# A first row group without GpSimd: ScalarE normalizes, LayerNorm chains are batched, and each tile's h half comes after the next tile's x2 half

### What does this kernel compute?

```
def _cxin_conv(x, a, eps, W, b):
    ax = a @ x
    h = ax + (1.0 + eps[0]) * ax
    for i in range(3):
        h = relu(h @ W[i].T + b[i])
    return h

h = maximum(layernorm(x), 0.0)                 # x: 4096 x 128
out1 = _cxin_conv(h,  adj, eps1, W1, b1)       # adj: 4096 x 4096, f32
out2 = _cxin_conv(x2, adj, eps2, W2, b2)       # x2: 4096 x 128
return x + concatenate((out1, out2), axis=1) @ Wm.T + bm
```

### What does the change do?

GpSimd has no work left. Its low part of x2 goes to VectorE. The normalization becomes a ScalarE activation per block of 128 nodes, relu(x * rstd + shift), with the shift (minus mean times rstd) worked out on VectorE, and the h low part becomes a plain subtraction. The chain from the statistics to 1/std runs over batches of chunks (one, one, two, two, two) instead of one chunk at a time. TensorE does the x2 half of tile t+1 before the h half of tile t. The loads are reordered (the first x2 and x chunks go out from ScalarE's queue), the split of the weights moves, an evacuation after the first tiles of a group moves by one tile, and a few matmuls on zeros are put between the first pieces. The allocations and semaphores that follow from this are left out of the diff.

```diff
-POOL_FROM = 1
-WARM = 8
+WARM = 9
...
+    BATCHES = ((0,), (1,), (2, 3), (4, 5), (6, 7))
+    BATCH_COLS = 2 * KB_TILE
...
-        x_cent = act_full[:, 0, 0:CHUNK]
+        h_full = act_full
...
+        def batch_of(c):
+            return next(n for n, chunks in enumerate(BATCHES) if c in chunks)
+
+        def batch_cols(n):
+            return KB_TILE * len(BATCHES[n])
+
+        def nodes_before(n):
+            return KB_TILE * BATCHES[n][0]
...
-            load_x2(0)
             for t in range(TILES):
+                if t > 0:
+                    load_x2(t)
                 for k, n, early in pieces(t):
                     if t >= RING:
                         sp.wait_ge(adj_lo_done, t - RING + 1)
                     cols = slice(k * ROWS, (k + n) * ROWS)
                     sp.dma_start(adj_raw[:, t % RING, cols], adj_tiles[0, t, :, cols]).then_inc(
                         adj_landed[t % RING] if early is None else early_landed[early], 16)
-                    if t == 0 and k == 0:
-                        load_x(0)
+                for c in {1: (1,), 2: (2, 3), 4: (4, 5), 6: (6, 7)}.get(t, ()):
+                    load_x(c)
                 if t == RING - 1:
                     sp.dma_start(eps_sb[:, :], eps.to_broadcast([P, 2])).then_inc(small_landed, 16)
                     sp.dma_start(bias[:, :], biases).then_inc(small_landed, 16)
                     sp.dma_start(w_raw[:, :], weights_t).then_inc(w_landed, 16)
-                if t + 1 < TILES:
-                    load_x(t + 1)
-                    load_x2(t + 1)
             with sp.Fori(1, GROUPS) as g:
                 for t in range(TILES):
                     load_tile(g, t)
-
-
-        @block.gpsimd
-        def _(pool):
-
-            pool.memset(pool_scratch[:, :], 0.0).then_inc(pool_scratch_set, 1)
-            pool.wait_ge(pool_scratch_set, 1)
-            pool.tensor_tensor(pool_scratch[:, 0:1], pool_scratch[:, 1:2], pool_scratch[:, 2:3], ALU.subtract)
-            for c in range(POOL_FROM, TILES):
-                pool.wait_ge(x2_landed[c % STAGE], 16 * (c // STAGE + 1))
-                pool.wait_ge(x2_hi_done, c + 1)
-                pool.tensor_tensor(chunk(feat_lo, X2, c), x2_raw[:, c % STAGE, :], chunk(feat_hi, X2, c),
-                                   ALU.subtract).then_inc(x2_lo_done, 1)
-
-                per_node = lambda v: v.to_broadcast([P, KB_TILE, P])
-                nodes = lambda v: v.rearrange("p (k d) -> p k d", k=KB_TILE)
-                pool.wait_ge(x_landed[c % STAGE], 16 * (c // STAGE + 1))
-                pool.wait_ge(moments_done, KB_TILE * (c + 1))
-                if c > POOL_FROM:
-                    pool.wait_ge(norm_done, c)
-                pool.tensor_tensor(nodes(x_cent), nodes(x_raw[:, c % STAGE, :]),
-                                   per_node(mean_var[:, c % 2, :, 0:1]), ALU.subtract).then_inc(cent_done, 1)
-                pool.wait_ge(cent_done, c - POOL_FROM + 1)
-                pool.wait_ge(std_step, 4 * c + 4)
-                pool.tensor_tensor(nodes(x_norm[:, :]), nodes(x_cent), per_node(rstd[:, :].rearrange("p (k o) -> p k o", o=1)),
-                                   ALU.mult).then_inc(norm_done, 1)
 
 
         @block.scalar
...
                 act.wait_ge(x2_landed[c % STAGE], 16 * (c // STAGE + 1))
                 act.activation(chunk(feat_hi, X2, c), x2_raw[:, c % STAGE, :], ACT.Copy).then_inc(x2_hi_done, 1)
 
-            def root_of_variance(c):
-                act.wait_ge(variance_done, c + 1)
-                act.activation(root[:, :], variance[:, :], ACT.Sqrt).then_inc(root_done, 1)
+            def root_of_variance(n):
+                act.wait_ge(variance_done, n + 1)
+                cols = slice(0, batch_cols(n))
+                act.activation(root[:, cols], variance[:, cols], ACT.Sqrt).then_inc(root_done, 1)
+
+            def normalize(c):
+
+                n = batch_of(c)
+                first = KB_TILE * BATCHES[n].index(c)
+                act.wait_ge(shift_done, n + 1)
+                if c >= 2:
+                    act.wait_ge(h_lo_done, c - 1)
+                for k in range(KB_TILE):
+                    cols = slice(k * P, (k + 1) * P)
+                    col = slice(first + k, first + k + 1)
+                    last = act.activation(h_full[:, c % 2, cols], x_raw[:, c % STAGE, cols], ACT.Relu,
+                                          scale=rstd[:, n % 2, col], bias=shift[:, n % 2, col])
+                last.then_inc(norm_done, 1)
 
             def split_h(c):
                 act.wait_ge(norm_done, c + 1)
-                act.activation(chunk(feat_hi, H, c), x_norm[:, :], ACT.Relu).then_inc(h_hi_done, 1)
+                act.activation(chunk(feat_hi, H, c), h_full[:, c % 2, :], ACT.Copy).then_inc(h_hi_done, 1)
 
             def take_aggregate(g, b):
 
...
                 act.dma_start(out_t[:, rows(g)], y_sb[:, :]).then_inc(res_in_y_out, 16)
 
 
+            act.dma_start(x2_raw[:, 0, :], x2[:, 0:CHUNK]).then_inc(x2_landed[0], 16)
+            act.dma_start(x_raw[:, 0, :], x[:, 0:CHUNK]).then_inc(x_landed[0], 16)
             act.wait_ge(act_scratch_set, 1)
             act.activation(act_scratch[:, 0:1], act_scratch[:, 1:2], ACT.Sqrt)
             split_x2(0)
-            for t in range(TILES):
-                for n, piece in enumerate(pieces(t)):
+            for n, piece in enumerate(pieces(0)):
+                split_piece(0, *piece)
+                if n == 2:
+                    root_of_variance(0)
+            split_x2(1)
+            split_piece(1, *pieces(1)[0])
+            normalize(0)
+            split_piece(1, *pieces(1)[1])
+            split_h(0)
+            for t in range(2, TILES):
+                split_x2(t)
+                if t in (2, 3, 5, 7):
+                    root_of_variance(batch_of(t - 1))
+                for piece in pieces(t):
                     split_piece(t, *piece)
-                    if t < 2 and n == 1 - t:
-                        root_of_variance(t)
-                if t + 1 < TILES:
-                    split_x2(t + 1)
-                split_h(t)
-                if 1 <= t < TILES - 1:
-                    root_of_variance(t + 1)
-                if t == TILES // 2:
+                normalize(t - 1)
+                split_h(t - 1)
+                if t == 5:
                     act.wait_ge(w_landed, 16)
                     act.activation(w_hi[:, :], w_raw[:, :], ACT.Copy).then_inc(w_hi_done, 1)
+            normalize(TILES - 1)
+            split_h(TILES - 1)
             load_residual(0)
             act.wait_ge(small_landed, 32)
             act.wait_ge(scale_done, 2)
+            act.wait_ge(h_lo_done, TILES - 1)
             with act.Fori(1, GROUPS) as g:
                 for t in range(TILES):
                     split_tile(g, t)
-                    if t == 1:
-                        for b in (X2, H):
-                            take_aggregate(g - 1, b)
+                    if t < 2:
+                        take_aggregate(g - 1, (X2, H)[t])
                     if 3 <= t < 3 + LAYERS:
                         for b in (X2, H):
                             take_layer(g - 1, t - 3, b)
...
                 dve.tensor_tensor(chunk(feat_lo, X2, c), x2_raw[:, c % STAGE, :], chunk(feat_hi, X2, c),
                                   ALU.subtract).then_inc(x2_lo_done, 1)
 
-            def node_stats(c, k):
-                if k == 0:
+            def moments(n):
+
+                for i, c in enumerate(BATCHES[n]):
                     dve.wait_ge(x_landed[c % STAGE], 16 * (c // STAGE + 1))
-                dve.bn_stats(stats[:, k, :], x_raw[:, c % STAGE, k * P:(k + 1) * P]).then_inc(stats_done, 1)
-
-            def variances(c):
-                for k in range(KB_TILE):
-                    dve.wait_ge(stats_done, KB_TILE * c + k + 1)
-                    dve.bn_aggr(mean_var[:, c % 2, k, :], stats[:, k, :]).then_inc(moments_done, 1)
-                dve.wait_ge(moments_done, KB_TILE * (c + 1))
-                dve.tensor_scalar(variance[:, :], mean_var[:, c % 2, :, 1], LN_EPS, None, ALU.add).then_inc(variance_done, 1)
-
-            def deviations(c, next_stats):
-
-
-
-                def between(k):
-                    if next_stats:
-                        node_stats(c + 1, k)
-
-                dve.wait_ge(root_done, c + 1)
-                dve.reciprocal(root_inv[:, :], root[:, :]).then_inc(std_step, 1)
-                between(0)
-                dve.wait_ge(std_step, 4 * c + 1)
-                dve.scalar_tensor_tensor(out=half_quot[:, :], in0=variance[:, :], scalar=0.5, in1=root_inv[:, :],
+                    for k in range(KB_TILE):
+                        dve.bn_stats(stats[:, i * KB_TILE + k, :],
+                                     x_raw[:, c % STAGE, k * P:(k + 1) * P]).then_inc(stats_done, 1)
+                for k in range(batch_cols(n)):
+                    dve.wait_ge(stats_done, nodes_before(n) + k + 1)
```

(116 more changed lines are left out.)

### What did one profiled run look like?

One profiled execution on the slowest core, in us unless ns is written; L12 is line 12 of the kernel. 1 busy time (PEld: TensorE's weight loads), 2 busy tenths in 40 slices (PEclk: granted clock), 3 DMA queues, 4 the chain that ended last, 5 costly groups with the idle time before them and its releaser, 6 DMA issues.

```text
span 420.7 us, 4813 instructions
## 1 busy us (share of the span) xinstructions
PE 407.3 (97%) x1732; PEld 325.6 (77%) x1732; DVE 250.5 (60%) x316; ACT 171.8 (41%) x156; POOL 41.5 (10%) x27
## 2 busy tenths in 40 slices
PE   6988799999999999999999999999999999999997
PEld 2666667888888888888888888888888888888882
DVE  4999979466456673466464664566734664646403
ACT  4645346364236434334343642354343343435101
POOL 0879760000000000000000000000000000000000
PEclk9999999999999999999999999999999999999999
DMA  7996447456643383526824567433745259140100
GB/s 243 406 410 219 170 171 261 194 200 209 240 171 129 106 298 145 199 101 217 290 69 170 199 172 277 167 129 106 270 174 199 100 208 303 64 174 0 50 2 25
DMA packets 15128, 76.12 MB, mean 181 GB/s; under 512 B 1936, under 2 KB 2192, under 8 KB 7312
## 3 DMA queue, kind: packets, MB, share of 16 engines
q1 hardware_dynamic: 12672, 71.84, 46.9%
q10 hardware_dynamic: 2448, 4.20, 3.2%
HBM read 73.93 MB, written 2.10 MB: 181 GB/s over the span
## 4 chain that ended last, share of the span: by engine, by line
PE 84%; DVE 9%; issue 3%; DMA 1%; ACT 1%; POOL 1%; SPq 0%; DVEq 0%; ACTq 0%; POOLq 0%
PE acc_x L487 36%; PE acc_h L487 36%; PE layer_ps L528 7%; DVE feat_lo L418 3%; PE merge_ps L528 2%; DVE adj_lo L363 2%; DMA adj_raw<-adj_tiles 1%; PE layer_ps L563 1%; DVE stats L374 1%; DVE half_quot L395 1%; POOL x_norm L227 1%; DVE variance L381 1%; DVE mean_var L379 0%; DVE w_lo L448 0%; ACT adj_hi L237 0%
## 5 line engine op out<-in xcount | busy, mean ns | idle before, releaser
L336 DVE TENSOR_TENSOR adj_lo<-adj_raw,adj_hi 128x2048 fp32r<-128x2048 f32 x56 | 127.6, 2290 | 24.6 <-ACT adj_hi L237 24.6
L237 ACT ACTIVATE adj_hi<-adj_raw 128x2048 fp32r<-128x2048 f32 x56 | 105.4, 1909 | 36.6 <-issue 31.5
L487 PE MATMUL acc_h<-adj_hi,feat_hi 128*128 128x512 f32 x256 | 101.1, 395 | 4.0 <-DVE feat_lo L418 4.0
L487 PE MATMUL acc_x<-adj_hi,feat_hi 128*128 128x512 f32 x256 | 101.1, 395 | 3.1 <-ACT adj_hi L247 2.5
L487 PE MATMUL acc_x<-adj_hi,feat_lo 128*128 128x512 f32 x256 | 100.5, 393 | 0.0
L487 PE MATMUL acc_h<-adj_hi,feat_lo 128*128 128x512 f32 x256 | 100.4, 392 | 0.0
L343 DVE CAST act_hi<-act_full 128x512 fp32r<-128x512 f32 x56 | 23.8, 425 | 100.4 <-ACT act_full L273 63.7
L487 PE MATMUL acc_x<-adj_lo,feat_hi 128*128 128x512 f32 x256 | 71.0, 396 | 2.2 <-DVE adj_lo L363 2.2
L273 ACT ACTIVATE act_full<-layer_ps,bias 128x512 f32<-128x512 f32 x42 | 29.0, 689 | 102.8 <-PE layer_ps L528 102.6
L487 PE MATMUL acc_h<-adj_lo,feat_hi 128*128 128x512 f32 x256 | 68.5, 389 | 0.0
L487 PEld LDWEIGHTS acc_h<-adj_hi,feat_hi 128*128 128x128 f32 x256 | 48.6, 190 | 16.9 <-issue 6.9
(11 more groups left out here) (54 smaller groups left out, 185.7 us busy)
## 6 DMA issues: line engine op xcount, KB each, us to landing
adj_raw<-adj_tiles SPq DMA_DIRECT2D x61, 1024.0 KB, 4.9
x_raw<-x SPq DMA_DIRECT2D x16, 256.0 KB, 7.5
adj_raw<-adj_tiles SPq DMA_DIRECT2D x4, 512.0 KB, 8.5
x_res<-x_t ACTq DMA_DIRECT2D x8, 256.0 KB, 3.8
y_t<-y_sb ACTq DMA_DIRECT2D x7, 256.0 KB, 2.6
adj_raw<-adj_tiles SPq DMA_DIRECT2D x4, 256.0 KB, 6.3
w_raw<-weights_t SPq DMA_DIRECT2D x1, 512.0 KB, 11.8
y_t<-y_sb ACTq DMA_DIRECT2D x2, 128.0 KB, 1.8
```

What stands on the lines that cost most here:

```text
L237: act.activation(adj_hi[:, t % RING, :], adj_raw[:, t % RING, :], ACT.Copy).then_inc(adj_hi_done, 1)
L336: dve.tensor_tensor(adj_lo[:, t % RING, :], adj_raw[:, t % RING, :], adj_hi[:, t % RING, :], ALU.subtract).then_inc(adj_lo_done, 1)
L487: mm = pe.matmul(acc[b][:, :], feat[:, b, kb * P:(kb + 1) * P], rows, start=(kb == 0 and not lo_tile and feat is feat_hi), stop=(kb == KBS ...
```

### What were the times without the change?

| | us |
|---|---|
| median of 3 runs (lowest, highest) | 421.64 (421.35, 422.04) |
| the profiled execution, its span | 420.7 |

### What was predicted before the run?

VectorE, slowed by GpSimd, was taken to bound the first row group, TensorE the later ones. Some 9 to 10 us less on VectorE, partly lost, starts the second group about 6 us earlier: 416 us, 412.5 to 419.5.

### Did it help?

The kernel now needs 1.1% less time.

| | before | after |
|---|---|---|
| median, us (lowest, highest) | 421.67 (421.35, 422.04) | 417.29 (417.19, 417.44) |
| ratio, 95% interval | | 0.9888 (0.9876, 0.9899) |
| span of the profiled execution, us | 420.7 | 415.5 |

The kernel is 4.4 us faster; 416 was forecast, 412.5 to 419.5. The profiled spans differ by 5.2 us, 0.8 us more. Wherever a run has both numbers, its time is 1.7 to 1.9 us above its span, so the span of 420.7 us belongs to an execution of an estimated 422.5 us: the one profiled before the change was slower than the four timed ones.

What follows compares the result with a forecast made beforehand.

Steps and rivals of the forecast that it cites:

- the silence of GpSimd: First row group, VectorE: GpSimd slows it, the h low part taking 0.69 us before GpSimd's work and averaging 1.51.
- The h low part: VectorE, first group: with GpSimd idle and a plain subtraction, 0.69 us each, 8 x 0.82 = 6.5 us saved.
- The x2 low parts: They come back to VectorE from GpSimd, 7 x 0.69 = 4.8 us added.
- The statistics: VectorE's stats fall from 0.272 to about 0.2 us, 32 x 0.07 = 2.3 us saved.
- The small chain steps: VectorE's tiny steps, such as the variance at 0.58 us, shrink and run five times instead of eight, about 4 us.
- The net of 9 to 10 us: VectorE, first group: some 9 to 10 us less work after savings and additions, not all of it arriving.
- the weight split: 2 us, moves behind the last h split, where the last h half covers it.
- 128x128 normalizing activation: ScalarE gets 32 pieces, up to 0.3 us each, 9.6 us in all, for which it still has room.
- The meetings: VectorE and ScalarE must meet at each root of a batch, perhaps 0.5 us four times.
- The way to a slower end: ScalarE's in-order queue, normalization before the next tile's split, starves both other engines 1 us a tile: 424 us; slower 0.08.
- The walk through the tiles: Second group starts near 59 to 60 us, about 6 us earlier; the TensorE-bound later groups keep it all.
- the two h halves: TensorE's new order covers the meetings' latency but leaves a last h half of 2.7 us twice behind the last tile.

### Why was the prediction right, and what was mis-sized in it?

**The cause.** The prediction held that the first row group runs at VectorE's pace, that GpSimd slows VectorE, and that the later groups, bound by TensorE, would keep whatever the first group wins. All three held. The main cause of the measured gain, 421.67 to 417.29 us, is that GpSimd no longer runs beside VectorE. With nothing changed in the old kernel but GpSimd's work handed to VectorE, the time was 416.9 us, ratio 0.9871 (0.9854, 0.9887); the whole change gave 417.29 us, 0.9888 (0.9876, 0.9899). Run the other way, the changed kernel with GpSimd doing useless work of the old shapes took 426.2 us, more than before the change. The prediction counted the silence of GpSimd as one of several savings; by itself it gives as much as the whole change.

**The terms of the sum.** The h low part was priced at 6.5 us saved; it went from 12.1 to 5.5 us. The price rests on one of 0.69 us at 12.6 us, said to lie before GpSimd's work; GpSimd's first subtraction is in fact recorded from 11.70 to 14.46 us, and there it was GpSimd that was held up. The number was right all the same: 0.688 us after the change. The x2 low parts were priced at 4.8 us added, and came at 0.686 us each, as forecast. The statistics were priced at 2.3 us saved; their mean was 0.272 us before and 0.279 after, and the next instruction starts 0.19 us after one of them in both, so that term was nothing (the busy sum, 8.1 to 6.6 us, falls only because neighbouring records overlap). The prediction priced them as if GpSimd held them up, and it did not, also not when its work was put back. The small chain steps were priced at about 4 us; the variance (4.6 us) and half_quot (4.2 us, another step of the chain to 1/std) alone fell to 0.8 us each, 7.2 us together. The two errors offset each other to within about 1 us, which is luck. The net of 9 to 10 us also counts the 2 us of the weight split, which moves and does not go away; without it these prices add up to 8.0 us. VectorE's busy time fell by 11.9 us, from 250.5 to 238.6.

**ScalarE.** Here the prediction was too low: 0.3 us was estimated for a 128x128 normalizing activation, and it took 0.48 us, 1.55 us for the four of a chunk. The Trainium skill, "ScalarE: Activation LUTs", section "Rules for kernel authors", budgets about 0.3 us per activation with a pointer bias and 0.83 ns an element, by which 128 columns would be an estimated 0.41 us; the trace has them 0.39 us apart (1.55 / 4). With one pass in place of four, which gives all four blocks the first one's scale and shift and so leaves the right normalization out, the kernel took 414.3 us: the split into four costs 3.0 us.

**The meetings.** VectorE and ScalarE must meet at the square root (the root) of each batch, priced at perhaps 0.5 us four times; that was also too low. ScalarE waited 9.7 us for the variance in four roots, and TensorE lost 1.4 and 1.1 us of its 2.9 us of waits for ScalarE's tile split right after two of them. After the change neither engine's total work binds but the loop through both: root, tile split, normalization, h split, x2 split, next tile split, VectorE's split, h low part, statistics, variance, root; 11.8 to 12.8 us for two tiles against TensorE's 10.9. The single normalizing pass shows it: VectorE's work stayed the same, the turns fell to 11.0 and 11.9 us, and the kernel became faster. The way to a slower end that the prediction named, ScalarE's in-order queue holding up the next tile by 1 us a tile for a time of 424 us, is real but smaller: TensorE's waits for ScalarE's tile split are 2.9 us in the whole group.

**The walk through the tiles.** The prediction, going through the tiles one by one, had the second group start near 59 to 60 us; it starts at 60.1, for 65.6 before. That is partly luck, since terms missed in both directions stand behind it. It also named the two h halves, 2.7 us each, that the new order leaves behind the last tile. That price was measured: with GpSimd silent, the new order alone makes the old kernel 3.1 us slower (420.0 against 416.9 us). On the old kernel with GpSimd at work the new order gains nothing either (ratio 1.0014, 1.0005 to 1.0024). In the changed kernel the order belongs to an arrangement in which h comes a tile later; whether that kernel would be faster with the old order was not tried.

**Where the rest of the change went.** Batching the chains is worth 2.3 us: with a chain at every tile the changed kernel took 419.6 us. The loop is no slower then (6.24 us a tile), but the last chain stands behind the last tile's split, and the last h half waits for it. The four-piece normalization takes 3.0 us, and the new order took 3.1 us on the old kernel with GpSimd silent. The whole change took no less time than the silence alone, 417.3 against 416.9 us; that its other parts about cancel is inferred from these two times. The reordered loads, the matmuls on zeros and the moved evacuation were not tried alone, and how the parts add up when they are combined in other ways was not measured.

### What carries over to other kernels?

Before giving GpSimd elementwise work beside a busy VectorE, look for tiny VectorE instructions (four columns, 0.7 us for 0.17) that end when a GpSimd instruction ends: here some 12 us of work handed back to VectorE made the kernel 5.5 us faster. A busy VectorE can be a waiting one, and the wait stands in the instruction's duration, not in the idle column. When work moves to an engine with room to spare, follow the loop of waits through both engines, not the busy sums, and look at what stands behind the last tile as well as at the pace of the loop. Test the smallest part of a large change by itself.

### What did the runs show of the hardware that was not expected?

VectorE's instructions are not all held by GpSimd. With GpSimd at work, the variance (0.92 us for 0.17) and the subtractions (1.5 us for 0.69) were; the statistics (0.27 to 0.28 us each with and without it) were not. The Trainium skill, "SBUF — State Buffer", section "SBUF: two separate sides", names as affected the VectorE operations with two SBUF inputs and those in a mode that uses both ports; the subtractions agree with it, and for the rest the rows show the durations only.

With TensorE's order alone changed, the granted clock of TensorE averaged 0.56 between 10 and 20 us, so that it ran for most of that stretch at 1.2 GHz, not 2.4. Columns: stretch, busy us of PE, PEld, DVE, ACT, POOL with instructions, granted clock, DMA share, GB/s.

```profile
10.00:20.00 10.00, 8.61 (x20) 5.33 (x19) 9.86 (x34) 5.80 (x11) 7.56 (x4) 0.56 1.03 404
```

TensorE had issued 14 matmuls in the 10 us ahead of it. With GpSimd silent and the same order it issued 14 and then 19, and the clock stayed at 1.00. It is not fixed by the kernel: the ten executions with the order alone changed had mean clocks from 0.983 to 1.000 over their whole span. What made the difference stays open.
